# Graph layer with a counting sort: more tiles and node columns through SyncE, three half-group buffers, byte addresses from VectorE, unrolled places

**Trace summary.** One profiled execution on the slowest core, in us unless ns is written; L12 is line 12 of the kernel. 1 busy time (PEld: TensorE's weight loads), 2 busy tenths in 40 slices (PEclk: granted clock), 3 DMA queues, 4 the chain that ended last, 5 costly groups with the idle time before them and its releaser, 6 DMA issues.

```text
span 1149.3 us, 23027 instructions
## 1 busy us (share of the span) xinstructions
PE 592.6 (52%) x5866; PEld 510.2 (44%) x5869; DVE 751.3 (65%) x1930; ACT 346.8 (30%) x1778; POOL 856.7 (75%) x896
## 2 busy tenths in 40 slices
PE   6889877373774444444467557444402323500046
PEld 6788767372674433334357247443402222400024
DVE  7999977778763444334497576444489998732924
ACT  6333345252453232333205135332211221300013
POOL 4777777777777777777777777777777777777774
PEclk9999999999999999999999965555555555555559
DMA  2010012013110101101010110101425645003421
GB/s 94 14 38 14 15 38 101 14 37 144 35 38 13 36 13 39 34 15 36 13 36 15 37 30 20 37 13 37 159 61 210 256 161 183 19 13 126 181 80 46
DMA packets 41453, 71.89 MB, mean 63 GB/s; under 512 B 21574, under 2 KB 35574, under 8 KB 39704
## 3 DMA queue, kind: packets, MB, share of 16 engines
q1 hardware_dynamic: 10568, 28.76, 7.6%
q0 software_dynamic: 27936, 15.57, 6.1%
q10 hardware_dynamic: 2864, 26.67, 5.8%
HBM read 30.33 MB, written 40.60 MB: 62 GB/s over the span
## 4 chain that ended last, share of the span: by engine, by line
POOL 45%; DVE 17%; issue 17%; PE 15%; ACT 3%; DMA 2%; DVEq 0%; POOLq 0%
POOL sorted L554 42%; DVE hot_c L949 4%; POOL got L599 2%; DVE rs L1216 2%; ACT hot_t L630 2%; PE match L788 2%; DVE rs L1218 2%; PE entry_p L798 2%; PE hot_tp L773 2%; PE match L789 2%; PE entry_p L799 2%; PE steps_p L767 2%; PE misc_p L879 1%; PE misc_p L754 1%; DVE hot_c L953 1%
## 5 line engine op out<-in xcount | busy, mean ns | idle before, releaser
L554 POOL DMA_INDIRECT sorted<-rows,place x799 | 775.4, 970 | 254.1 <-issue 240.4
L641 ACT ACTIVATE rank_of<-match 128x128 bf16<-128x128 f32 x806 | 209.7, 292 | 330.5 <-PE match L789 227.6
L798 PE MATMUL entry_p<-part,hot_t 95*128 95x33 bf16 x806 | 112.9, 243 | 249.3 <-DVE part L988 249.2
L788 PE MATMUL match<-hot_t 128*128 128x128 bf16 x806 | 178.9, 310 | 97.3 <-ACT hot_t L630 97.3
L798 PEld LDWEIGHTS entry_p<-part,hot_t 95*128 95x128 bf16 x806 | 97.8, 126 | 263.3 <-DVE part L988 263.2
L630 ACT COPY hot_t<-hot_tp 128x1024 bf16<-128x1024 bf16 (+1 forms) x101 | 102.0, 1010 | 324.8 <-PE hot_tp L773 323.6
L789 PE MATMUL match<-before,ident_b 128*128 128x128 bf16 x806 | 181.8, 314 | 0.0
L641 ACT ACTIVATION_READ_ACCUMULATOR rank_of<-match 128x1 f32 x806 | 180.3, 224 | 0.0
L788 PEld LDWEIGHTS match<-hot_t 128*128 128x128 bf16 x806 | 116.3, 146 | 119.5 <-issue 112.7
L1002 DVE TENSOR_TENSOR place<-base,rank 128x8 f32 (+2 forms) x101 | 17.0, 169 | 211.2 <-POOLq L565 156.0
L789 PEld LDWEIGHTS match<-before,ident_b 128*128 128x128 bf16 x806 | 118.5, 147 | 0.3 <-issue 0.3
(11 more groups left out here) (173 smaller groups left out, 857.7 us busy)
## 6 DMA issues: line engine op xcount, KB each, us to landing
scanned<-rs ACTq DMA_DIRECT2D x4, 4096.0 KB, 15.9
sorted<-rows SPq DMA_DIRECT2D x896, 0.1 KB
rows<-in_edge_attr SPq DMA_DIRECT2D x20, 640.0 KB
sorted<-rows,place POOLq DMA_INDIRECT x799
xs<-sorted SPq DMA_DIRECT2D x4, 2048.0 KB, 9.9
feat<-scanned SPq DMA_DIRECT2D x500, 0.2 KB
scanned<-rs ACTq DMA_DIRECT2D x1, 4288.0 KB, 12.9
scanned<-rs ACTq DMA_DIRECT2D x1, 3584.0 KB
```

Source lines behind the costliest of these rows:

```text
L554: pool.indirect_dma_start(out=sorted_d[s], out_offset=bass.IndirectOffsetOnAxis(ap=place[0:n, slot, t:t + 1], axis=0), in_=rows[0:n, slot, ...
L641: ins = nc.scalar.activation(rank_of[:, par, t, :], match[h][:, (t % (BT // 2)) * P:(t % (BT // 2) + 1) * P], ACT.Relu, accum_out=rank[:, ...
L788: nc.tensor.matmul(o, hot_t[:, par, t, :], hot_t[:, par, t, :], start=True, stop=False)
L798: nc.tensor.matmul(o, hot_t[0:HI, par, t, :], part1[0:HI, par, :, t], start=True, stop=False)
```

**Old kernel.**

- time, median of 3 runs: 1152.51 us (1151.0 to 1152.94)
- profiled execution: time, span: 1151.22 us, 1149.3 us
- busy: POOL, DVE, PE, ACT: 856.7, 751.3, 592.6, 346.8 us
- indirect scatters on POOL (L554): 799, 775.4 us busy, 254.1 us idle ahead of them
- copies of single rows by SyncE: 896 to `sorted`, 500 to `feat`
- chain that ended last: POOL 45%, DVE 17%, issue 17%, PE 15%

**Task.**

```python
# x [3125, 64], src [103125], edge_attr [103125, 32] f32, N = 3125
seg_sum = segment_sum(edge_attr, src, N)
seg_max = segment_max(edge_attr, src, N)          # 0 where a node has no edge
cnt     = segment_sum(ones, src, N)
h = concat([seg_sum, seg_max, seg_sum / max(cnt, 1), u[0]], axis=1)   # 97 columns
h = relu(h @ W1 + b1) @ W2 + b2                   # 128 hidden, 64 out
out = layernorm(x + h)
```

**Modification.** Three half-group buffers in place of two; ten tiles in place of seven by SyncE (`ROW_BATCHES`); nine node columns in place of four by SyncE (`NODE_S`), their addresses loaded through a ring of four; VectorE writes byte addresses (place x 128) of these tiles into a ring of four, which SyncE stores, so SyncE's registers need no product; SyncE's order is a list of steps; VectorE's batches of places are unrolled. The transposes of batch 0 stand between the counts on TensorE, and its ranks ahead of the table stores on ScalarE. GpSimd fetches all 25 columns of part 1 ahead of the repair of part 2, and VectorE repairs ahead of both joins. The last block of two columns becomes two of one, whose squares are summed by ScalarE.

```diff
+RING_H = 3
-ROW_HALVES = tuple(range(2, 15, 2))
+ROW_BATCHES = (5, 10, 15, 21, 26, 31, 36, 86, 91, 96)
-NODE_S = 4
+NODE_S = 9
+NODE_RING = 4
+ROW_RING = 4
 PLAN:
-        ("join", 1, 0), ("mend", 2), ("join", 1, 1)]
+        ("mend", 2), ("join", 1, 0), ("join", 1, 1)]
 POOL_PLAN:
-             ("fetch", 1, 0, EARLY_J), ("mend", 2), ("fetch", 1, EARLY_J, NODE_J), ("fetch", 2, 0, NODE_J)]
+             ("fetch", 1, 0, NODE_J), ("mend", 2), ("fetch", 2, 0, NODE_J)]
+SP_PLAN = [('at', 0), ('get', 0), ('rows', 0, 0), ('rows', 0, 1), ('half', 3), ('rows', 0, 2), ('at', 1), ('rows', 0, 3),
...
+           ('half', 10), ('nodes', 0, 3), ('half', 11), ('nodes', 3, 7), ('half', 12), ('nodes', 7, 11), ('half', 13),
...
+           ('nodes', 23, 27), ('half', 17), ('at', 7), ('nodes', 27, 28), ('get', 7), ('nodes', 28, 29), ('rows', 7, 0),
+           ('load', 1, 0), ('load', 1, 1), ('rows', 7, 1), ('half', 18), ('load', 1, 2), ('at', 8), ('rows', 7, 2),
+           ('get', 8), ('rows', 7, 3), ('rows', 8, 0), ('load', 1, 3), ('rows', 8, 1), ('half', 19), ('rest',),
+           ('rows', 8, 2), ('rows', 8, 3), ('nodes', 29, 31), ('at', 9), ('nodes', 31, 32), ('get', 9), ('nodes', 32, 33),
+           ('rows', 9, 0), ('rows', 9, 1), ('rows', 9, 2), ('rows', 9, 3), ('load', 2, 0), ('load', 2, 1), ('nodes', 33, 36)]
-BLOCKS = [4, 4, 4, 3, 3, 3, 2, 2]
+BLOCKS = [4, 4, 4, 3, 3, 3, 2, 1, 1]
 load_half:
-                g, h = n // 2, n % 2
-                if n >= 2:
-                    sp.wait_ge(scattered, (n - 1) * HALF)
+                h, old = n % RING_H, n - RING_H
+                if old >= 0:
+                    sp.wait_ge(scattered, (old + 1) * HALF)
+                rows_moved(old)
 row_piece:
-                    sp.dma_start(flat[:, bass.ds(at[r] * FE, FE)], rows[p:p + 1, n % 2 * HALF, ROW_T, :]).then_inc(row_out[n % 2][k], 16)
+                    sp.dma_start(flat[:, bass.ds(at[r], 4 * FE)],
+                                 rows[p:p + 1, b % (RING_H * HALF), ROW_T, :].bitcast(U8)).then_inc(row_out[n % RING_H][k], 16)
 ScalarE, first count:
                         copy_batch(0, 0)
+                        rank_batch(0, 0)
 TensorE, counts:
                             count_batch(a, a % 2, BT, a == 0, a == a1 - 1, s)
+                            if a == 1:
+                                pe.wait_ge(const_ready, 1)
+                                turn_batch(0, 0)
-                    if s == 0:
-                        turn_batch(0, 0)
 VectorE, place_batch:
                 v.tensor_tensor(place[:, slot, 0:nt], base[:, 0:nt], rank[:, par, 0:nt], ALU.add).then_inc(place_ready, 1)
+                if b in ROW_BATCHES:
+                    i = ROW_BATCHES.index(b)
+                    if i >= ROW_RING:
+                        dve.wait_ge(row_at_out, 16 * (i + 1 - ROW_RING))
+                    dve.wait_ge(place_ready, b + 1)
+                    v.tensor_scalar(row_b[:, i % ROW_RING:i % ROW_RING + 1], place[:, slot, ROW_T:ROW_T + 1], 4.0 * FE, None,
+                                    ALU.mult).then_inc(row_b_ready, 1)
 VectorE, places:
-                            with dve.Fori(g, g + n) as gg:
-                                with dve.Fori(0, HALF) as kk:
-                                    place_pair(gg, kk, gg * (2 * HALF * BSTEPS) + kk * (2 * BSTEPS) + (st.n - g * 2 * HALF * BSTEPS))
+                    for q in range(q, q_loops):
+                        place_pair(q // HALF, q % HALF, st.n)
 ScalarE, last stage:
+                    if b - a == 1:
+                        nc.scalar.activation(sq[:, a, :], y[:, a, :], ACT.Square, accum_out=var[:, a:b]).then_inc(sq_ready, 1)
```

More of the change, by code:

```diff
@@ L67 @@
 N_HALVES = 2 * N_GROUPS
-ROW_HALVES = tuple(range(2, 15, 2))
+RING_H = 3
+REST_SLOT = N_HALVES % RING_H * HALF
+ROW_BATCHES = (5, 10, 15, 21, 26, 31, 36, 86, 91, 96)
 ROW_T = BT - 1
@@ L113 @@
              ("scatter", 8, 10), ("rest",), ("mend", 1), ("fetch", 0, NODE_S, NODE_S + 1), ("landed",), ("fetch", 0, NODE_S + 1, NODE_J),
-             ("fetch", 1, 0, EARLY_J), ("mend", 2), ("fetch", 1, EARLY_J, NODE_J), ("fetch", 2, 0, NODE_J)]
-BLOCKS = [4, 4, 4, 3, 3, 3, 2, 2]
+             ("fetch", 1, 0, NODE_J), ("mend", 2), ("fetch", 2, 0, NODE_J)]
+SP_PLAN = [('at', 0), ('get', 0), ('rows', 0, 0), ('rows', 0, 1), ('half', 3), ('rows', 0, 2), ('at', 1), ('rows', 0, 3),
+           ('get', 1), ('rows', 1, 0), ('rows', 1, 1), ('half', 4), ('at', 2), ('rows', 1, 2), ('get', 2), ('node_at',),
+           ('rows', 1, 3), ('load', 0, 0), ('at', 3), ('rows', 2, 0), ('half', 5), ('get', 3), ('rows', 2, 1),
+           ('rows', 2, 2), ('rows', 2, 3), ('half', 6), ('at', 4), ('rows', 3, 0), ('get', 4), ('rows', 3, 1),
+           ('rows', 3, 2), ('rows', 3, 3), ('half', 7), ('at', 5), ('rows', 4, 0), ('get', 5), ('rows', 4, 1),
+           ('rows', 4, 2), ('rows', 4, 3), ('half', 8), ('at', 6), ('rows', 5, 0), ('get', 6), ('rows', 5, 1),
+           ('rows', 5, 2), ('rows', 5, 3), ('half', 9), ('rows', 6, 0), ('rows', 6, 1), ('rows', 6, 2), ('rows', 6, 3),
+           ('half', 10), ('nodes', 0, 3), ('half', 11), ('nodes', 3, 7), ('half', 12), ('nodes', 7, 11), ('half', 13),
+           ('nodes', 11, 15), ('half', 14), ('nodes', 15, 19), ('half', 15), ('nodes', 19, 23), ('half', 16),
+           ('nodes', 23, 27), ('half', 17), ('at', 7), ('nodes', 27, 28), ('get', 7), ('nodes', 28, 29), ('rows', 7, 0),
[4 more added lines that the diff above has]
+BLOCKS = [4, 4, 4, 3, 3, 3, 2, 1, 1]
 blocks = [(sum(BLOCKS[:k]), sum(BLOCKS[:k + 1])) for k in range(len(BLOCKS))]
@@ L128, in gnn_kernel @@
     counts_d = [nc.dram_tensor(f"counts_{s}", [HI * LO], F32, kind="Internal").ap() for s in range(NP_)]
-    row_at_d = nc.dram_tensor("row_at_d", [2, P], U32, kind="Internal").ap()
-    node_at_d = nc.dram_tensor("node_at_d", [max(NODE_S, 1), P], U32, kind="Internal").ap()
+    row_at_d = nc.dram_tensor("row_at_d", [len(ROW_BATCHES), P], U32, kind="Internal").ap()
+    node_at_d = nc.dram_tensor("node_at_d", [NODE_S, P], U32, kind="Internal").ap()
     def node_rows(k):
@@ L137, in by_row, with by_slot @@
     def by_row(n, h=None):
-        return len([k for k in ROW_HALVES if k <= n and h in (None, k % 2)])
+        return len([k for k in ROW_BATCHES if k // HALF <= n and h in (None, k // HALF % RING_H)])
+    def by_slot(b):
+        return len([k for k in ROW_BATCHES if k <= b and k % HALF == b % HALF])
     def by_partition(a):
@@ L191, in gnn_kernel @@
         place = sb("place", [P, GB, BT], U32)
[L192 to L195, removed]
+        node_b = sb("node_b", [P, NODE_S], U32)
+        row_b = sb("row_b", [P, ROW_RING], U32)
+        rows = sb("rows", [P, RING_H * HALF, BT, FE])
         end_n = sb("end_n", [P, NP_, NODE_J])
@@ L253, in gnn_kernel @@
         ht = xs[:, :, :, :].rearrange("p a b c -> p (a b c)")[:, 2 * COLS:4 * COLS].rearrange("p (a b) -> p a b", a=2)
+        row_at = slot_i[0:1, 0:2 * P].bitcast(U32).rearrange("a (b p) -> a b p", p=P)
+        node_at = ramp_i[0:1, 0:NODE_RING * P].bitcast(U32).rearrange("a (b p) -> a b p", p=P)
         kept = rs[:, :, :, :].rearrange("p a b c -> p (a b c)").bitcast(BF16)[:, 0:KEPT * BT * P].rearrange(
@@ L309, in gnn_kernel @@
         place_ready = sem("place_ready")
-        rows_in = [sem(f"rows_in{h}") for h in range(2)]
+        rows_in = [sem(f"rows_in{h}") for h in range(RING_H)]
         rest_in = sem("rest_in")
@@ L313, in gnn_kernel @@
         scattered = sem("scattered")
+        row_b_ready = sem("row_b_ready")
         row_at_out = sem("row_at_out")
         row_at_in = sem("row_at_in")
-        row_out = [[sem(f"row_out{h}_{k}") for k in range(PIECES)] for h in range(2)]
+        row_out = [[sem(f"row_out{h}_{k}") for k in range(PIECES)] for h in range(RING_H)]
         node_ready = sem("node_ready")
         node_at_out = sem("node_at_out")
-        node_at_in = sem("node_at_in")
+        node_at_in = [sem(f"node_at_in{j}") for j in range(NODE_RING)]
         node_in = [sem(f"node_in{k}") for k in range(PIECES)]
@@ L386, in _, with rows_moved @@
             edge_main = edges[0:P * MAIN, :].rearrange("(p t) f -> p (t f)", p=P)
+            def rows_moved(n):
+                moved = by_row(n, n % RING_H)
+                for k in range(PIECES if moved else 0):
+                    sp.wait_ge(row_out[n % RING_H][k], 16 * ROW_N * moved)
             def load_half(n):
-                g, h = n // 2, n % 2
-                if n >= 2:
-                    sp.wait_ge(scattered, (n - 1) * HALF)
-                if n - 2 in ROW_HALVES:
-                    for k in range(PIECES):
-                        sp.wait_ge(row_out[h][k], 16 * ROW_N * by_row(n - 2, h))
+                h, old = n % RING_H, n - RING_H
+                if old >= 0:
+                    sp.wait_ge(scattered, (old + 1) * HALF)
+                rows_moved(old)
                 w = HALF * BT * FE
@@ L401, in _ @@
             load_half(1)
+            load_half(2)
```

(110 more changed lines are left out.)

**Predicted.** GpSimd's queue of indirect copies was taken to bound the kernel. Terms of -3.8, -1.3, -1.3 and -1 us summed to -7.4 us, 1145.1 us; SyncE's possible lateness moved this to 1146 us, between 1142.5 and 1152.

**Effect.** New time over old: 1.074, so slower.

The changed kernel takes 1236.76 us (median of 4 runs, 1235.37 to 1240.79) against 1152.35 us before (median of 4): the ratio is 1.074, with a 95% interval of 1.0713 to 1.0767. It is slower by 84 us.

What follows compares the result with a forecast made beforehand.

Steps and rivals of the forecast that it cites:

- GpSimd's queue bounds the kernel: Whole kernel: GpSimd's indirect copies run from 25.47 to past 1100 us without a hole, a scatter starting every 1.275 us.
- three scatters fewer: GpSimd's stream of scatters: three tiles more by SyncE's queue take three scatters off GpSimd, -3.8 us.
- an earlier first scatter: Start of the kernel: batch 0 is transposed and ranked earlier, so its place comes sooner; about -1.3 us, an estimate.
- a shorter repair: Repair of part 2: copy's start to write's landing at most 6.2 us without joins, against 7.5 us; about -1.3 us.
- shorter last blocks: End of the kernel: a last block of one column and a reduction less, -1 us.
- the sum of SyncE's time: SyncE's queue ahead of part 2's load: 1280 + 1125 copies at 0.40 us, some 960 us, with waits between.
- 0 to 8 us late: Part 2's load on SyncE, due near 1042 us: reckoned 0 to 8 us late, the first 3 being slack.
- The price of a copy: SyncE's row and node copies: 0.40 us each with byte addresses, loads of addresses included.
- The way to slower: SyncE falls 15 us behind, part 2's load and scan start as much later, end about 1157 us; slower had chance 0.07.

**Why the prediction was wrong.**

**The main cause.** The kernel is 84 us slower because the change gives SyncE more single-row copies than it can issue before its next duty: 2405 in place of 1396. With four node columns in place of nine for SyncE, and all else of the change kept, the kernel took 1148.45 us; with nine columns and the three late row tiles given back to GpSimd, 1173.07 us; with both given back, 1151.73 us; the kernel before took 1150.06 us on that chip. All other parts of the change together cost nothing that can be told from zero; single ones were not tried, and some of them are of opposite sign (five fetches ahead of the repair, a shorter round trip behind it).

**"GpSimd's queue bounds the kernel" was right of the kernel before, not of the one after.** The chain that ended last was 45% GpSimd before and is 58% SyncE's queue after. (Between 799 scatters lie 798 steps, so one starts every 1.277 us and not every 1.275; no term changes by it.) The terms of the forecast's sum (three scatters fewer, an earlier first scatter, a shorter repair, shorter last blocks: -7.4 us together) belong to a GpSimd that is never kept waiting. That they are real is shown in part. Three row tiles off GpSimd were forecast at 3.8 us and gave 3.3 us where SyncE was in time. The first scatter came 0.8 us earlier and not 1.3. The repair's round trip was forecast to shrink by 1.3 us and shrank by 3.3 (4.5 in place of 7.8 us), but with four columns by SyncE the repair also starts five fetches later. The end behind the last fetch was forecast 1 us shorter; it is 10.6 us with SyncE's old share and 11.1 us with four columns, against 12.4 before, but 13.5 us in the changed kernel itself, at a granted clock of 0.63 against 0.80 before. So this term was not gained in the kernel it was forecast for, and what of it the last blocks give was not tried apart from the clock.

**The step that failed is the sum of SyncE's time: "0 to 8 us late".** The price of a copy was right: with byte addresses a tile of 128 rows takes 48.4 us and 2.5 us for the address load ahead of it, 0.40 us a copy, as forecast. But 960 us of copies were set against a load due near 1042 us without a time for the first of them. It starts at 80.5 us, and 2312 copies stand ahead of part 2's load: 80.5 + 2312 x 0.40 = 1005 us. The load is due at 1042 us, where it went out with four node columns. So 37 us were left for everything else, and this everything else was named ("half loads, round trips of addresses and waits for scans") but never added up. It is 131 us (1136.25 - 1005): 74 us of waits behind the first copy (30.2 for VectorE's node addresses, 14.4 for a scan, 10.5 for the landing of the stored node addresses, 10.5 for places, 8.6 for shorter ones), 33 us because copies ran slower in some stretches, and 24 us of half loads, stores and gaps. Late: 131 - 37 = 94 us. With the same copies and the wait for node addresses taken away, 22 of its 30 us were not caught by other waits, and part 2's load went out 19.8 us earlier: such a wait is paid for nearly one for one. The kernel took 1213.75 us, 23 us less, 2.5 of them behind the last fetch.

The kernel before had the warning in its own rows. What SP's queue waited for there:

```profile
SPq L397 <- POOLq L565: 177.8, 11, 55.2
...
SPq L447 <- DMA row_at_d<-place: 65.8, 7, 13.4
...
SPq L426 <- POOLq L565: 24.6, 2, 13.4
...
SPq L453 <- DMA row_at<-row_at_d: 14.4, 7, 2.7
```

At the prediction's prices the change puts 332 us more of copies ahead of part 2's load (2312 x 0.40 = 925 against 896 x 0.45 + 500 x 0.38 = 593). Against them stand the 202 us in which SyncE waited for scatters (177.8 + 24.6) and a first row copy 47 us earlier (80.5 in the changed kernel against 127.0 us). That leaves some 83 us of lateness, an estimate from these rows; 0 to 8 us would have needed every wait for round trips of addresses (65.8 + 14.4 us) to go away as well.

**A second way in which lateness costs was overlooked.** The forecast looked at part 2's load alone. But SyncE was already late at part 1's load (888.9 us against 817.6 us). VectorE therefore stood 57.5 us before part 1's scan, and the places of the last batches, which follow the scans on VectorE, came late: GpSimd stood 33.5 us for them after 880 us. With the three late row tiles back on GpSimd this way alone remained, as part 2's load then waited 53.0 us for the scatters: part 1's load went out at 881.9 us, the last scatter started at 1070.6 us in place of 1044.6, and the kernel took 1173.07 us. In the changed kernel it is hidden: the last scatter starts at 1077.5 us, 59 us ahead of part 2's load.

**The way to slower had the right form and a sixth of the size.** It was put as SyncE falling 15 us behind, with 1157 us. SyncE fell 94 us behind.

**SyncE's queue was full of issuing, not of data.** From 509.8 to 849.9 us it waits for nothing and issues copies and address loads, while the 16 DMA engines are 10% busy (mean share of that window). The Trainium skill, "Perfetto Trace Analysis", section "What 'DMA-bound' means", counts as one kind of such a bound that the sequencer which issues the copies is filled with them from end to end, which shows the making of descriptors and not the movement of data. This trace agrees for that stretch.

**What to carry to other kernels.**

An engine that looks idle because nothing of it is counted as busy has a budget all the same: write down each duty with its deadline, add price times count, and then add every wait that stands in its order, each from a row; what is left has to be larger than nothing at each deadline, not only at the last. When work moves from a bounding queue to a helper, the helper's other duties (here the loads that feed the scans) inherit its lateness, and it comes back on a third engine. To find out what a broad change is worth, give back only the moved share: here the rest of the change was worth nothing that could be measured and the three row tiles 3.3 us.

**What the runs showed of the hardware.**

SyncE issues a single-row copy to or from a register's address every 0.32 us when nothing disturbs it (32 node copies of 256 bytes in 10.23 us, 32 row copies of 128 bytes in 10.21 us, both in the changed kernel), and a load of 32 addresses into its registers takes 2.12 us. The row copies of the kernel before took 0.08 us more each: per copy their trace has one more register operation of 37 ns, the product that the byte addresses make needless. That is about half of the 0.08 us; what the rest is stays open.

Single-row copies slowed down to about 1 us each in stretches in which large stores were under way. Lines from the changed kernel's chain of waits (start us, us), each the issue of one row copy, which takes 0.23 us elsewhere:

```profile
961.09 1.46 SPq L494
...
987.02 1.00 SPq L494
...
994.80 1.63 SPq L494
...
1021.59 0.96 SPq L494
```

In the changed kernel ScalarE's queue sent stores of scanned chunks of 4 MB at 951.7, 985.8 and 1019.9 us, and 32 copies that started at 982.06 us took 18.28 us in place of 10.2. These stretches begin about 1 us behind the start of a store and last some 10 us; a store takes 19.2 us to land (median). That the stores are the cause was not tried by itself. The Trainium skill, "DMA: Bandwidth & Descriptors", section "Issuing engines are not separate DMA queues", says that copies started by different engines run on the same 16 DMA engines and interleave, and that the time an engine spends to start one is usually small beside the copy. The first is in line with these stretches. On the second: the last row copy ahead of part 2's load landed 1.05 us after its start, so at 0.32 us the start of a copy is about a third of it, and as SyncE starts one copy after another, the starts alone add up to some 740 us here (2312 x 0.32).
